# A graph layer on one core: node tiles cut into three parts, zeroing bunched, waits and end-of-loop order changed

## What was changed

- The 11 node tiles of the sorting stage are cut into parts (0: transpose, normalise, product B; 1: product U; 2: product A) for TensorE and ScalarE. One part stands behind each group, two behind a few, and the last tile's three behind the last group. Before, a whole tile stood behind every second or third group.
- The tile of zeros lies at the end of the one-hot space, in the second buffer. VectorE waits for all the zeroing before group 1, not before group 0. GpSimd issues two last pairs a tile, in tiles 2 to 7, where it issued one in each of tiles 2 to 13.
- TensorE's wait ahead of its first tile covers the three large weights; the small loads of ub1, the rows of bias3 and the edge weights have waits at their own first use.
- At the end of the sorting stage `finish_stage(NG - 2)` stands ahead of the waits and the large memset, and GpSimd takes the last node tile behind its last scatters.
- At the end of the pair stage w_out is loaded ahead of the store of the counts, and ub2 behind the first U and xh of the update stage; only the load of the counts waits for their store.

```diff
+    PARTS = [(t, p) for t in range(FRONT, NT) for p in range(3)]
+    def parts_after(s):
+        n = len(PARTS) - 3
+        return [part for i, part in enumerate(PARTS) if s == (i * (NG - 1) // n if i < n else NG - 1)]
     def tile_after(s):
-        for t in range(FRONT, NT):
-            if s == NG - 1 - (NT - 1 - t) * (NG - 2) // (NT - 1 - FRONT):
+        for t, p in parts_after(s):
+            if p == 0:
                 return t
...
         carve = carver(onehot_f)
-        zero = carve(128, 2 * REC)
         src_i = carve(NP, EC).bitcast(i32)
...
         blocks = carve(128, CELLS)
+        zero = carve(128, 2 * REC)
...
@@ block.sync
+            sp.wait_ge(z_summed, NPAIR)
+            sp.wait_ge(transposed, NPAIR)
+            sp.dma_start(w_out, uW2.rearrange("(k p) h -> p k h", p=128)).then_inc(out_loaded, 16)
             sp.wait_ge(cnt_set, 1)
             sp.dma_start(cnt_dram[:, :], cnt_sb).then_inc(cnt_stored, 16)
-            sp.wait_ge(transposed, NPAIR)
-            sp.dma_start(w_out, uW2.rearrange("(k p) h -> p k h", p=128)).then_inc(out_loaded, 16)
...
-            sp.wait_ge(cnt_stored, 16)
-            sp.dma_start(ub2_rows, ub2.rearrange("(o h) -> o h", o=1).to_broadcast([NP, D])).then_inc(ub2_loaded, 16)
...
@@ load_late, behind the loads of U and xh
+                if isinstance(t, int) and t == 0:
+                    sp.dma_start(ub2_rows, ub2.rearrange("(o h) -> o h", o=1).to_broadcast([NP, D])
+                                 ).then_inc(ub2_loaded, 16)
+                    sp.wait_ge(cnt_stored, 16)
                 sp.dma_start(cnt_rows[:, ds(NP * t, NP)], cnt_dram[ds(t, 1), :].to_broadcast([128, NP])
...
@@ block.gpsimd
-                if t >= 2 and ZSP + t - 2 < NT:
-                    zero_last_pair(pool, 1, ZSP + t - 2)
+                if t >= 2:
+                    for i in range(ZSP + 2 * (t - 2), min(ZSP + 2 * (t - 1), NT)):
+                        zero_last_pair(pool, 1, i)
...
             for s in range(NG):
                 t = tile_after(s)
-                if t is not None:
+                if t is not None and t < NT - 1:
                     node_part(t)
                     low_A(t - 1)
...
+            node_part(NT - 1)
+            low_A(NT - 2)
             low_A(NT - 1)
...
@@ block.scalar and block.tensor, in their loops over the groups
-                if tile_after(s) is not None:
-                    node_part(tile_after(s))
+                for t, p in parts_after(s):
+                    node_part(t, p)
...
@@ block.vector
-            dve.wait_ge(tail_zeroed, 16)
-            dve.wait_ge(zeroed[0], 16 * ZSP)
-            dve.wait_ge(zeroed[1], 16 * (NT - ZSP))
...
                 wait(dve, sets_done, banks_before(s - 1))
+                if s == 1:
+                    dve.wait_ge(tail_zeroed, 16)
+                    dve.wait_ge(zeroed[0], 16 * ZSP)
+                    dve.wait_ge(zeroed[1], 16 * (NT - ZSP))
...
+            finish_stage(NG - 2)
             dve.wait_ge(masked_set, NG)
             for r in range(2):
                 dve.wait_ge(xh_stored[r], 16 * ((NT - 1) // 2))
             v.memset(S_flat[:, 2 * Q0:], 0.0).then_inc(S_zeroed, 1)
-            finish_stage(NG - 2)
             finish_stage(NG - 1)
...
@@ block.tensor, ahead of the first tile; we_placed is waited for ahead of the pairs, bias3 at tile 0's A
-            pe.wait_ge(w_loaded, 16 * (3 + KH))
-            pe.wait_ge(we_placed, 16 * (NSLOT + 3))
+            pe.wait_ge(w_loaded, 16 * 3)
             transpose_h(0)
```

More of the change, by code:

```diff
@@ L240, in gnn_layer_kernel @@
         x_loaded = [sem(f"x_loaded{r}") for r in range(XR)]
+        bias_placed, ub1_loaded = sem("bias_placed"), sem("ub1_loaded")
         we_split, we_placed, w3_loaded = sem("we_split"), sem("we_placed"), sem("w3_loaded")
@@ L369, in _ @@
                 sp.dma_start(ub1_cols[:, c:c + 1], ub1[c * 128:(c + 1) * 128].rearrange("(p o) -> p o", o=1)
-                             ).then_inc(w_loaded, 16)
+                             ).then_inc(ub1_loaded, 16)
             sp.wait_ge(we_split, 1)
+            for k in range(3):
+                sp.dma_start(bias3[k:k + 1, :], we_b[k][DE:DE + 1, :]).then_inc(bias_placed, 16)
             for k in range(NSLOT):
                 sp.dma_start(w_edge[k * DE:(k + 1) * DE, :], we_b[k % 3][0:DE, :]).then_inc(we_placed, 16)
-            for k in range(3):
-                sp.dma_start(bias3[k:k + 1, :], we_b[k][DE:DE + 1, :]).then_inc(we_placed, 16)
             sp.wait_ge(zero_set, 1)
@@ L544, in copy_hT, with node_part @@
                        ).then_inc(hT_set, 1)
[L546 to L567, removed]
+            def node_part(t, p):
+                if p == 0:
+                    if t + 4 < NT:
+                        std(t + 4)
+                    if t + 2 < NT:
+                        normalise(t + 2)
+                    if t + 1 < NT:
+                        copy_hT(t + 1)
+                    act.wait_ge(B_done, t + 1)
+                    wait(act, B_stored, 16 * t)
+                    a.copy(B_sb, ps[0:NP, 1, :]).then_inc(B_set, 1)
+                    act.wait_ge(B_set, t + 1)
+                    act.dma_start(B_dram[t * NP:(t + 1) * NP, :], B_sb).then_inc(B_stored, 16)
+                elif p == 1:
+                    act.wait_ge(U_done, t + 1)
+                    wait(act, U_stored, 16 * t)
+                    a.copy(U_sb, ps[:, 3, 0:KH * NP]).then_inc(U_set, 1)
+                    act.wait_ge(U_set, t + 1)
+                    act.dma_start(U_dram[t, :, :], U_sb).then_inc(U_stored, 16)
+                else:
+                    act.wait_ge(A_done, t + 1)
+                    if t == FRONT:
+                        act.wait_ge(places_done, 1)
+                    a.copy(A[:, t, 0, :], ps[0:NP, 2, :])
+                    a.copy(A[:, t, 1, :].bitcast(f32), ps[0:NP, 2, :]).then_inc(A_set, 1)
             def stage_bank(s, b):
@@ L616, in _ @@
                     piece2(1)
-                node_part(t)
+                for p in range(3):
+                    node_part(t, p)
             for s in range(NG):
@@ L685, in _ @@
             a.copy(cnt_sb, ps[0:NT, 1, 0:NP]).then_inc(cnt_set, 1)
-            act.wait_ge(w_loaded, 16 * (3 + KH))
+            act.wait_ge(ub1_loaded, 16 * KH)
             evacuate_sums(0)
@@ L927, in _ @@
             v.memset(S_flat[:, 2 * Q0:], 0.0).then_inc(S_zeroed, 1)
-            finish_stage(NG - 2)
             finish_stage(NG - 1)
-            dve.wait_ge(we_placed, 16 * (NSLOT + 3))
+            dve.wait_ge(we_placed, 16 * NSLOT)
+            dve.wait_ge(bias_placed, 16 * 3)
             dve.wait_ge(tail_zeroed, 16)
@@ L999, in finish @@
                     stage(t + 1)
+                if isinstance(t, int) and t == 0:
+                    dve.wait_ge(ub2_loaded, 16)
                 wait(dve, late_loaded[r], 48 * n + 48)
@@ L1016, in _ @@
             stage(0)
-            dve.wait_ge(ub2_loaded, 16)
             over_blocks(dve, finish)
@@ L1055, in transpose_h, with node_part @@
                 last.then_inc(hT_done, 1)
[L1057 to L1067, removed]
-                    for k in range(KD):
[L1069 to L1074, removed]
+            def node_part(t, p):
+                if p == 0:
+                    if t + 1 < NT:
+                        transpose_h(t + 1)
+                    pe.wait_ge(hT_set, t + 1)
+                    wait(pe, B_set, t)
+                    for k in range(KD):
+                        last = mm(ps[0:NP, 1, :], hT[t % 2][:, k, 0:NP], w_dst[:, k, :], start=k == 0, stop=k == KD - 1)
+                    last.then_inc(B_done, 1)
+                elif p == 1:
+                    wait(pe, U_set, t)
+                    for c in range(KH):
+                        o = ps[:, 3, c * NP:(c + 1) * NP]
+                        for k in range(KD):
+                            last = mm(o, w_node[:, k, c * 128:(c + 1) * 128], hT[t % 2][:, k, 0:NP],
+                                      start=k == 0, stop=k == KD - 1)
+                    last.then_inc(U_done, 1)
+                else:
+                    if t == 0:
+                        pe.wait_ge(bias_placed, 16 * 3)
+                    wait(pe, A_set, t)
+                    for k in range(KD):
+                        mm(ps[0:NP, 2, :], hT[t % 2][:, k, 0:NP], w_src[:, k, :], start=k == 0, stop=False)
+                    mm(ps[0:NP, 2, :], onesb[0:3, 0:NP], bias3[:, :], start=False, stop=True).then_inc(A_done, 1)
             def group(s):
@@ L1148, in _ @@
             pe.wait_ge(order_done, 1)
+            pe.wait_ge(we_placed, 16 * NSLOT)
             transposes(0, 0)
```

## The computation

```python
h = relu(layernorm(x))                                  # (3125, 256)
m = relu(concat(h[src], h[dst], edge_attr) @ mW1 + mb1) @ mW2 + mb2   # 53125 edges, hidden 512
agg = segment_sum(m, src, num_segments=3125)
u = relu(concat(h, agg) @ uW1 + ub1) @ uW2 + ub2
out = x + h + u
```

## Where the time went without the edit

| what | before |
|---|---|
| median of 3 runs | 1300.57 us (1295.79 to 1301.27) |
| the profiled execution | 1299.64 us, span 1298.0 us |
| busy share of the span | TensorE (PE) 93%, VectorE (DVE) 86%, ScalarE (ACT) 57%, GpSimd (POOL) 54% |
| mean granted TensorE clock | 0.978 |
| front stage | 0 to about 141 us |
| sorting stage, to the first gather | about 141 to 398 us |
| pair stage | about 398 to 1141 us |
| update stage | about 1141 to 1298 us |

### One profiled run, no edit

One profiled execution on the slowest core, in us unless ns is written; L12 is line 12 of the kernel. 1 busy time (PEld: TensorE's weight loads), 2 busy tenths in 40 slices (PEclk: granted clock), 3 DMA queues, 4 the chain that ended last, 5 costly groups with the idle time before them and its releaser, 6 DMA issues.

```text
span 1298.0 us, 29686 instructions
## 1 busy us (share of the span) xinstructions
PE 1207.2 (93%) x6878; PEld 805.6 (62%) x6879; DVE 1111.7 (86%) x1960; ACT 739.9 (57%) x2101; POOL 699.4 (54%) x669
## 2 busy tenths in 40 slices
PE   4589699999986999999999999999999999979998
PEld 2355578878773555555555555555555555469997
DVE  7999699999984999999999999999999999744553
ACT  1245355455554767777777777777777777523232
POOL 1184187777766666666666666666666666400000
PEclk9799899999996999999999999999999999999999
DMA  5444233332336777676767677666777768856300
GB/s 162 112 138 132 83 103 118 119 123 102 122 104 197 197 196 195 194 195 196 194 195 194 189 201 194 194 195 189 202 193 195 197 193 173 162 140 179 102 22 26
DMA packets 120587, 204.97 MB, mean 158 GB/s; under 512 B 20381, under 2 KB 80788, under 8 KB 120538
## 3 DMA queue, kind: packets, MB, share of 16 engines
q0 software_dynamic: 44256, 142.09, 39.5%
q1 hardware_dynamic: 65606, 45.22, 12.6%
q10 hardware_dynamic: 10676, 17.05, 4.3%
HBM read 164.63 MB, written 39.52 MB: 157 GB/s over the span
## 4 chain that ended last, share of the span: by engine, by line
PE 73%; DVE 8%; issue 7%; DMA 5%; POOL 4%; POOLq 1%; ACT 1%; SPq 0%; DVEq 0%; ACTq 0%
PE ps L1118 17%; PE ps L1129 15%; PE ps L1120 8%; PE ps L1194 7%; PE ps L1085 6%; PE ps L1133 5%; PE ps L1135 4%; DVE S L898 3%; PE ps L1185 3%; PE ps L1107 2%; PE ps L1109 2%; POOL records L493 2%; DMA mid<-B_dram,w_node 1%; POOLq L335 1%; DMA mid<-B_dram,rec 1%
## 5 line engine op out<-in xcount | busy, mean ns | idle before, releaser
L1118 PE MATMUL ps<-A,selT 125*128 x960 | 379.4, 505 | 3.5 <-ACT x_ring L639 1.9
L967 DVE TENSOR_TENSOR mid<-ps,mid 128x1024 f32<-128x1024 f32 x240 | 293.8, 1224 | 25.2 <-DMA mid<-B_dram,rec 10.3
L507 POOL DMA_INDIRECT mid<-B_dram,w_node x240 | 231.7, 966 | 139.9 <-DVE hid_lo L974 96.7
L507 POOL DMA_INDIRECT mid<-B_dram,rec x240 | 233.0, 971 | 129.7 <-DVE hid_lo L974 79.5
L1118 PEld LDWEIGHTS ps<-A,selT 125*128 125x128 f32 x960 | 184.7, 194 | 135.6 <-issue 112.7
L1129 PE MATMUL ps<-hid,sel 128*125 128x512 f32 x480 | 245.8, 594 | 0.0
L637 ACT CAST selT<-ps 128x256 fp32r<-128x256 f32 x240 | 89.3, 372 | 205.6 <-PE ps L1109 185.1
L959 DVE TENSOR_TENSOR S<-S,ps 125x512 f32 x240 | 164.9, 687 | 37.6 <-PE ps L1129 34.1
L493 POOL DMA_INDIRECT records<-mid,block_row x114 | 155.2, 1362 | 73.9 <-DVE mid L891 46.2
L1120 PE MATMUL ps<-w_edge,eT 128*128 128x512 bf16 x480 | 188.8, 393 | 0.0
L1085 PE MATMUL ps<-tiles,S 125*128 125x208 bf16 x1690 | 156.5, 254 | 26.4 <-DVE tiles L910 13.3
(11 more groups left out here) (200 smaller groups left out, 1697.3 us busy)
## 6 DMA issues: line engine op xcount, KB each, us to landing
rec<-records SPq DMA_DIRECT2D x120, 66.0 KB
w_node<-records SPq DMA_DIRECT2D x120, 66.0 KB
B_dram<-rec ACTq DMA_DIRECT2D x25, 250.0 KB
U_dram<-selb ACTq DMA_DIRECT2D x25, 250.0 KB, 5.2
late<-U_dram SPq DMA_DIRECT2D x25, 250.0 KB
mid<-B_dram,rec POOLq DMA_INDIRECT x240
mid<-B_dram,w_node POOLq DMA_INDIRECT x240
mid<-in_edge_attr_dram SPq DMA_DIRECT2D x28, 117.2 KB
```

Source lines behind the costliest of these rows:

```text
L507: nc.gpsimd.indirect_dma_start(g[:, s % RING, u, :], None, B_dram[:, :], bass.IndirectOffsetOnAxis(ap=rec_i[s][:, u, 0:1], axis=0)).then_i ...
L967: v.tensor_tensor(g[:, s % RING, :, :], z_ps[s % 2], g[:, s % RING, :, :], ALU.add).then_inc(z_summed, 1)
L1118: mm(z_ps[b][:, u, :], selT[0:NP, b, u, :], A[:, ds(k, 1), n, :].rearrange("p t h -> p (t h)"), start=n == 0, stop=False)
```

## Forecast, written ahead of the run

The prediction took VectorE to set the pace throughout the sorting stage, with gains where VectorE or the path stands still. Its terms, 10 - 1 + 5 + 2.5 = 16.5 us, gave 1284 us, range 1277 to 1293.

## Measured

Change in run time: -1.2%.

| what | before | changed |
|---|---|---|
| median | 1300.92 us (1295.79 to 1302.24, 4 runs) | 1284.07 us (1279.7 to 1287.7, 4 runs) |
| ratio of the times | | 0.9876, 95% interval 0.9829 to 0.9924 |
| the profiled execution | 1299.64 us, span 1298.0 us | 1279.70 us, span 1278.0 us |
| busy: TensorE, VectorE | 93%, 86% | 94%, 87% |
| mean granted TensorE clock | 0.978 | 0.983 |

The changed kernel takes 1.24% less, 16 us. Its four runs fall in two pairs, 1279.70 and 1280.89, and 1287.24 and 1287.70 us; the profile is of the fastest. For that reason it was profiled a second time among the experiments (span 1285.0 us), and both traces are read here.

The account below looks back on a forecast made before the run.

Parts of the forecast that it names:

- VectorE's wait for the last zeroed pair: Start of the sorting loop: zeroing done by tile 7 and waited for at group 1 starts it about 10 us earlier.
- in the front VectorE waits for nothing: Front of the sorting stage: VectorE sets the pace without waiting, so earlier first products on TensorE bring little there.
- The end of the loop: Sorting stage's end: tile 23 ends earlier, stage closed ahead of the memset; scatters begin near 379 less the shift, about 5 us.
- The parts: Middle of the sorting stage: VectorE is busy 108.72 of 110 us, so cutting node tiles into parts should bring little.
- this lag: Start of the sorting loop: TensorE should have finished its front tiles just in time; 1 us taken off the gain.
- The load of the counts: Pair stage's end: w_out gone ahead and other loads issued sooner shorten this 5.87 us load on the chain, gaining 2.5 us.
- The pairs and the update stage: After the sorting stage: the pairs and the update tiles stay as they are, with no gain counted.

## Afterwards

### Why the prediction was right, and where its terms were not

The changed kernel was profiled twice, with spans of 1278.0 and 1285.0 us (before: 1298.0); these are its first and second trace. The forecast was 1284 us, 1277 to 1293; measured were 1284.07 and, in a second set of runs, 1286.01 us. The forecast sum was a gain of 10 - 1 us at the start of the sorting loop, 5 us at its end and 2.5 us in the load of the counts. The total came out right and the main cause was named. That it was met within 2 us is partly luck: the span fell by 20.0 us in the first trace and by 13.0 in the second, and the forecast 16.5 lies between. Against the second trace all three terms were too large, and what filled the gap was not forecast.

- **Main cause, as forecast: VectorE's wait for the last zeroed pair.** Before the change VectorE had its row tables at 135.66 us and stood idle for 10.5 us until that pair had landed. With the zeroing change alone on the kernel before it took 9.8 us less (ratio 0.9917, interval 0.9890 to 0.9944). With the zeroing put back in the changed kernel the ratio to before rose from 0.9876 (0.9885 in the second set) to 0.9948, which is 9.4 (8.2) us, uncertain by 5 to 7. Either half alone, two pairs a tile on GpSimd (ratio 0.9944, no wait left) or the wait moved to the second group (0.9935, 2.4 us of it left), takes away most of the same wait.
- **The step that failed: that in the front VectorE waits for nothing, so that its row tables come as before and the loop starts 10 us earlier.** In the trace of before it nearly held (from 60 us to the end of the row tables the longest wait was 0.4 us); in most others it did not. In five of the seven traces of changed kernels VectorE waited 4.8 to 6.6 us for a tile of x at about 123 us, and had its row tables at 139.1 to 140.4 us, where it was 135.66 before. The loop of the changed kernel began 12.1 us earlier in the trace without that wait and 6.2 us earlier in the one with it (139.93 against 146.12). The x tile hangs on the store that frees its slot, and that store held the next load back for 6.6 to 7.3 us in the five traces where it was issued just behind ScalarE's store of a B tile, and for 2.7 to 4.5 us in the three where it was issued ahead of it. The wait appears with bunched zeroing alone and with the old zeroing beside the other changes, so neither is its one cause; the old wait for the zeroing, which ended at 146 us, covers such a delay whole (with the zeroing put back one-hots began at 146.48 us in spite of it, against 146.12). Only one execution of the kernel before was profiled, so whether the x tile is late there too in others is not known.
- **The end of the loop, forecast at 5 us.** From the first one-hot to the first sum with gathered rows the changed kernel took 258.0 and 258.3 us, against 259.7 before: 1.4 to 1.7 us. The first scatter of the last group did come 5 us closer to the first one-hot (in the first trace 17.1 us earlier, less the 12.1 of the start), and that of the last full group, which the forecast was about, 3.3 to 3.5 us closer, but the last scatter then stood idle for 3.7 us in both traces of the changed kernel, where it had been 0.7, so only 2 us were left.
- **The parts, which the forecast said bring little in mid-loop.** Against the kernel before that is so: VectorE was busy 108.80 of 110 us, and 108.72 before. But the comparison that matters is with whole tiles in a loop that starts early. With whole tiles behind the groups and all else as changed the stretch took 263.25 us, 5 us more than with parts; VectorE waited 2.7 us for TensorE instead of 0.4, and 6.8 instead of 4.8 us for ScalarE's staging at the loop's end. That is one trace, and the medians are 3 to 5 us apart (1289.14 against 1286.01 and 1284.07) with intervals that overlap. With the zeroing change alone on the kernel before, and so with whole tiles too, the stretch took 263.7 us; with the zeroing put back beside the parts, 258.2. The old idle 10 us had let TensorE finish its front tiles, at 142.2 us; in the five traces with the late x tile it stood idle for 3.7 to 6.4 us ahead of the last of them and ended them at 147.6 to 150.0 us. The forecast took off 1 us for this lag; against the kernel before, the stretch was 2 to 6 us longer in the four traces with whole tiles and no idle stretch ahead of the loop (the longest, with the moved wait, has 2.4 us of that wait in it), and no longer with parts.
- **The load of the counts, forecast at 2.5 us**, is worth 1.5 us. The load itself took 5.17 us on the chain of waits, where it had taken 5.87; most of the rest is that the store of the counts, 1.38 us, no longer stands on the chain. It took 8.73 us from the copy to the first addition before, 7.18 and 7.20 after, 7.2 to 7.3 in the other kernels with the new order, and 8.3 to 9.0 in those with the old one.
- **The pairs and the update stage, said to stay as they are.** The pairs took 732.6 and 733.4 us, against 735.8 in the one trace of before, and the update stage 146.2, against 147.6. In the three kernels whose change touches nothing there they took 732.6 to 733.9 us too, and the update stage is 146.2 to 149.0 us in the others, with either order, so most of these 3.8 to 4.6 us is scatter between executions. A part of it goes with TensorE's clock. Before, TensorE stood still from 390 to 394 us, and its granted clock was 0.50 (1.2 GHz) from 394 to 410 us and 0.82 on average from 410 to 414, while the first pairs ran; the first sum with gathered rows was at 405.84. In the first trace of the changed kernel it was 0.50 from 382 to 394 us, and the mean was 0.99 from 394 to 398 us, 2 us behind its first such sum. In the four traces where the clock stayed low for 5 to 7 us behind that sum the pairs took 733.6 to 735.8 us, in the four where it was 0 to 2 us, 732.6 to 733.4. The Trainium skill ("TensorE: Matmul & The Clock Gate", section "What's actually happening") says that the low clock is the default and that activity lifts it; the low clock behind TensorE's idle time agrees with that.

By the second trace of the changed kernel the difference of the spans, 13.0 us, is 6.2 (start) + 1.4 (loop and its end) + 2.4 (pairs) + 1.5 (counts) + 1.4 (update stage).

### What to carry to other kernels

When a wait is taken away, look for what it had hidden: the engine next in line that used it to catch up, and a wait that ended just inside it. Both were here: TensorE had used the idle stretch for its front tiles, and VectorE's wait for an x tile made the gain at the loop's start 6.2 us in one trace, where it was 12.1 in the other. That an engine hardly waits in one trace is weak evidence where a ring of loads and stores feeds it: the same store took 2.7 us in one trace and over 7 in others. Read how far ahead of its use each load landed.

### What the runs showed of the hardware that was not expected

The timeline of GpSimd in the second trace of the changed kernel, at the last scatters:

```profile
378.46 0.96 POOL L504 DMA_INDIRECT records<-mid,block_row  x1 [0.30 <-issue]
380.01 0.96 POOL L504 DMA_INDIRECT records<-mid,block_row  x1 [0.59 <-DVE mid L905]
384.68 0.96 POOL L504 DMA_INDIRECT records<-mid,block_row  x1 [3.71 <-issue]
```

The last of the six scatters of the last two groups comes after 3.71 us of idle, for which the profile names nothing. It was 3.70 us in the first trace, 3.75 with the zeroing put back and 2.84 with whole tiles, all kernels where GpSimd's work on the last node tile stands behind the scatters; where that work stands between the fourth and the fifth, it was 0.30 (wait moved alone), 0.70 (before), 1.23 (bunching alone) and 1.24 us (the whole zeroing change alone). What it waits for was not found, and no run tried the old order of GpSimd alone. In all four traces with the long idle time VectorE's second memset, of 3.26 us, falls into it and ends 0.1 to 1.0 us ahead of the scatter (in the second trace of the changed kernel 380.48 to 383.74). But in the traces of before and of bunching alone two or three scatters ran beside that memset 1.27 us apart, so it is not shown to be the cause either.

Also left open is what makes the x store fall behind the B store in some executions and ahead of it in others, whether that order is the cause of the slow store or only goes with it, and how much the earlier first products of TensorE have to do with it; that part was not run alone. The time from this x store to the next load was 2.7 to 7.3 us for the same 125 KB.
